# A recommendation network's last layers: one batch half finished ahead of the other's turning, and products that wait part by part

**Profile.** How to read it: one execution, slowest core, us unless ns; L and a number is a source line. 1 busy time by engine, 2 the same in 40 slices (tenths; PEclk the granted TensorE clock), 3 DMA queues, 4 the chain that set the end, 5 groups by cost and what they waited for, 6 DMA issues and landing times. The chain is left out here.

```text
span 3095.6 us, 38959 instructions
## 1 busy us (share of the span) xinstructions
PE 2960.3 (96%) x15084; PEld 2438.2 (79%) x15084; DVE 1346.5 (43%) x1975; ACT 1078.4 (35%) x1571; POOL 1041.3 (34%) x499
## 2 busy tenths in 40 slices
PE   8999999999999999999979999969999989999997
PEld 7787788878778778888858888857788778887785
DVE  2104344300110344330046665654545446999963
ACT  2112232212211223221232332332334335888852
POOL 4444444444444444444433333322525310000100
PEclk9999999999999999999989999988999999999999
DMA  4222223343332222333331011032354353333610
GB/s 171 99 102 96 92 98 116 108 171 127 108 113 96 101 92 92 122 102 124 120 136 43 30 42 42 3 112 85 129 195 176 124 185 129 109 123 100 217 69 14
DMA packets 129903, 333.50 MB, mean 108 GB/s; under 512 B 16114, under 2 KB 64242, under 8 KB 118516
## 3 DMA queue, kind: packets, MB, share of 16 engines
q1 hardware_dynamic: 119764, 282.46, 26.3%
q0 software_dynamic: 10016, 49.35, 4.7%
HBM read 263.09 MB, written 68.69 MB: 107 GB/s over the span
## 5 line engine op out<-in xcount | busy, mean ns | idle before, releaser
L248 POOL TENSOR_TENSOR w_lo<-raw,w_hi 128x1024 fp32r<-128x1024 f32 x272 | 656.8, 2415 | 880.8 <-ACT w_hi L212 880.8
L212 ACT ACTIVATE w_hi<-raw 128x1024 fp32r<-128x1024 f32 x272 | 288.6, 1061 | 1151.1 <-PE acc L283 1140.3
L281 PE MATMUL acc<-w_hi,a_hi 128*128 128x512 f32 x1152 | 457.2, 397 | 26.4 <-DVE a_lo L310 15.8
L282 PE MATMUL acc<-w_lo,a_hi 128*128 128x512 f32 x1152 | 450.6, 391 | 0.0
L283 PE MATMUL acc<-w_hi,a_lo 128*128 128x512 f32 x1152 | 450.4, 391 | 0.0
L281 PEld LDWEIGHTS acc<-w_hi,a_hi 128*128 128x128 f32 x1152 | 217.3, 189 | 82.2 <-issue 16.2
L283 PEld LDWEIGHTS acc<-w_hi,a_lo 128*128 128x128 f32 x1152 | 217.2, 189 | 46.5
L282 PEld LDWEIGHTS acc<-w_lo,a_hi 128*128 128x128 f32 x1152 | 217.5, 189 | 43.2
L579 PE MATMUL qk_acc<-s_hi,qk_hi 128*128 128x512 f32 x512 | 205.5, 401 | 23.1 <-POOL s_lo L546 19.6
L281 PE MATMUL acc<-b_hi,w_hi 128*128 128x512 f32 x512 | 203.3, 397 | 1.8 <-DVE hid_i L357 1.8
L581 PE MATMUL qk_acc<-s_hi,qk_lo 128*128 128x512 f32 x512 | 202.6, 396 | 0.0
(11 more groups left out here) (353 smaller groups left out, 6396.2 us busy)
## 6 DMA issues: line engine op xcount, KB each, us to landing
raw<-enc_w SPq DMA_DIRECT2D x272, 512.0 KB, 3.4
s_raw<-s_t SPq DMA_DIRECT2D x32, 1024.0 KB, 7.2
a_t<-a_out SPq DMA_DIRECT2D x64, 512.0 KB, 4.6
a_in_sb_shared<-a_t POOLq DMA_DIRECT2D x32, 1024.0 KB, 5.2
late_w<-piece SPq DMA_DIRECT2D x18, 512.0 KB, 5.3
hid_r<-x_t SPq DMA_DIRECT2D x8, 1024.0 KB, 9.1
s_t<-hid_r SPq DMA_DIRECT2D x32, 256.0 KB, 3.6
s_t<-hid_i SPq DMA_DIRECT2D x32, 256.0 KB, 3.7
```

The lines of the kernel that those rows point to most:

```text
L212: act.activation(w_hi[:, u % 2], raw[:, u % 2], ACT.Copy).then_inc(w_hi_done, 1)
L248: pool.tensor_tensor(w_lo[:, u % 2], raw[:, u % 2], w_hi[:, u % 2], ALU.subtract).then_inc(raw_free, 1)
L281: pe.matmul(acc[t][:, :], s_hi, m_hi, start=(k == 0), stop=False)
L282: pe.matmul(acc[t][:, :], s_hi, m_lo, start=False, stop=False)
```

**Timings so far.**

| what | value |
|---|---|
| median of three runs | 3099.55 us |
| the profiled execution, and its span | 3097.36 us, 3095.6 us |
| TensorE busy over the span | 2960.3 us (96%) |
| TensorE busy, granted clock, 3030 to 3040 us | 10.00 of 10 us, 1.00 |
| the same, 3040 to 3050 us | 5.10 of 10 us, 0.95 |
| the same, 3050 to 3060 us | 7.79 of 10 us, 0.54 |
| the same, 3060 to 3070 us | 9.13 of 10 us, 1.00 |
| the same, 3070 to 3080 us | 8.98 of 10 us, 1.00 |
| the same, 3080 to 3095.6 us | 10.20 of 15.6 us, 0.89 |
| first half's last layers: first product, activation of the second result | 3057.50 us, 3064.06 us |
| second half's `top`: first product may start, last row read | 3066.77 us, 3077.92 us |
| step from one product to the next in `top` (chain of waits) | 0.23 us |
| the same in `last_layers` at 3084.43 us | 0.43 us |

**Computes.**

```python
mr = sup_r @ meas_Mr.T - sup_i @ meas_Mi.T
mi = sup_r @ meas_Mi.T + sup_i @ meas_Mr.T
amp = jnp.sqrt(mr ** 2 + mi ** 2)
z = gelu(_ln(amp @ post_W.T + post_b, post_g, post_be))      # 1024 x 512 ("post")
h = jnp.concatenate([z, r_x], axis=1)
h = jnp.maximum(h @ W_top1 + b_top1, 0.0)                    # 1024 x 512 ("top")
h = jnp.maximum(h @ W_top2 + b_top2, 0.0)                    # 1024 x 256 ("last layers")
y = h @ W_top3                                               # 1024 x 1
```

**Change tried.** Three things. First, TensorE and ScalarE take the first half's `last_layers` ahead of the second half's turning and Gelu. Second, VectorE makes the low parts of the first half's `top` result ahead of the second half's layer norm. Third, `top` and `last_layers` no longer wait for all four low parts: their first product waits for the low part of each k just before its three matmuls. The work is the same.

```diff
--- before.py
+++ after.py
@@ -1551,8 +1551,8 @@
             gelu(0)
             last_amp_high()
             top_high(0)
+            last_layers(0)
             gelu(1)
-            last_layers(0)
             top_high(1)
             last_layers(1)
 
@@ -1565,9 +1565,12 @@
                     mm = pe.transpose(turn[i % 2][:, t * P:(t + 1) * P], src(t), ident)
                 mm.then_inc(turned, 1)
 
-            def product(bank, terms, done):
+            def product(bank, terms, done, low=None):
+
 
                 for i, (s_hi, s_lo, m_hi, m_lo) in enumerate(terms):
+                    if low is not None:
+                        pe.wait_ge(lo_done, low + i)
                     pe.matmul(bank, s_hi, m_hi, start=(i == 0), stop=False)
                     pe.matmul(bank, s_hi, m_lo, start=False, stop=False)
                     mm = pe.matmul(bank, s_lo, m_hi, start=False, stop=(i == len(terms) - 1))
@@ -1647,7 +1650,7 @@
                     pe.wait_ge(mi_done, u - 1)
                 product(bank(acc_c), meas(1, 0) + meas(0, 1), c_done)
 
-            def layer(kind, half, x_hi, x_lo, m_hi, m_lo, ts):
+            def layer(kind, half, x_hi, x_lo, m_hi, m_lo, ts, low=None):
 
                 for t in ts:
                     r = ROW[kind, half, t]
@@ -1658,7 +1661,8 @@
                     if (kind, half, t) == ("post", 1, 0):
                         pe.wait_ge(mr_done, LAST_U + 1)
                     product(acc_a[r % 2][:, :], [(x_hi[:, k, t * P:(t + 1) * P], x_lo[:, k, t * P:(t + 1) * P],
-                                                  m_hi[:, k, :], m_lo[:, k, :]) for k in range(DK)], row_done)
+                                                  m_hi[:, k, :], m_lo[:, k, :]) for k in range(DK)], row_done,
+                            low if t == ts[0] else None)
 
             def post(half, ts=range(TPH)):
                 pe.wait_ge(post_in, 32)
@@ -1679,8 +1683,7 @@
 
             def top(half):
                 pe.wait_ge(top1_in, 32)
-                pe.wait_ge(lo_done, TURN["z", half] + DK + 2)
-                layer("top", half, z_hi, z_lo, top1_hi, top1_lo, range(TPH))
+                layer("top", half, z_hi, z_lo, top1_hi, top1_lo, range(TPH), TURN["z", half] + 3)
 
             def turn_top(half):
                 pe.wait_ge(row_out, ROW["top", half, TPH - 1] + 1)
@@ -1690,14 +1693,14 @@
             def last_layers(half):
                 pe.wait_ge(top2_in, 32)
                 pe.wait_ge(cols_in, 48)
-                pe.wait_ge(lo_done, TURN["h", half] + DK + 2)
                 if half == 0:
                     pe.wait_ge(b_out, LAST_U + 1)
                 else:
                     pe.wait_ge(h2_done, half * 2)
                 for j in range(2):
                     product(acc_b[j][:, :], [(top2_hi[:, k, j * P:(j + 1) * P], top2_lo[:, k, j * P:(j + 1) * P],
-                                              h_hi[:, k, :], h_lo[:, k, :]) for k in range(DK)], h2_acc)
+                                              h_hi[:, k, :], h_lo[:, k, :]) for k in range(DK)], h2_acc,
+                            TURN["h", half] + 3 if j == 0 else None)
 
                 if half == 0:
                     pe.wait_ge(mi_done, LAST_U + 1)
@@ -2004,8 +2007,8 @@
             last_amp_low()
             top(0)
             add_bias(1, range(3, TPH))
+            top_low(0)
             layer_norm(1)
-            top_low(0)
             gelu_low(1)
             top(1)
             top_low(1)
```

**After the run.** Run time stayed within half a per cent, down by 0.3%.

| | before | after |
|---|---|---|
| median, lowest and highest of seven runs each | 3099.55 us (3098.70 to 3100.03) | 3090.29 us (3086.65 to 3091.11) |
| span of the profiled execution | 3095.6 us | 3089.1 us |

The ratio after to before is 0.997, with a 95% interval of 0.9961 to 0.998: the kernel is 9.3 us faster, and the interval leaves 6 to 12 us.

A forecast was written before the change was run, and what follows sets the result against it. The last 52 us, where TensorE alternates with short steps of other engines, bound the change. Gains of 5.4 to 6.6 us early, 1.5 in the tail and up to 1.3 more were summed to about 7.3: 3092.2 us, range 3090.1 to 3094.4.

The forecast's parts named there:

- The term of the tail: Second half's last layers start behind the last turning, 3082.1 not 3083.67: 1.5 us, up to 1.3 more without half-speed products.
- one step of the early stretch: Second half's `top` waits in its first row for the last low part, 6.8 to 7.9 us after turning starts.
- the part that the clock was to play in the tail: Up to 1.3 us more gained if the half-speed products in the second half's last layers vanish.
- The low parts ahead of the layer norm: First half's low parts done at 3045.2, its last turning near 3047.1; the 3.6 us norm ends at 3052.2.
- The first half's last layers run at 0.23 us a product: 24 products end near 3052.6; after activation and final product TensorE is free at about 3055.4 for the second half's turning.
- `top(1)` starts behind the fourth turning: Second half's `top` may begin near 3060, against 3066.77 before.
- The way to a slower time: First half's last layers at 0.43 us a product take 10.3 us; `top` starts near 3065, kernel ends near 3101 us.

**Why the prediction was right, and where its sizes were off.**

The change made the kernel 9.3 us faster (3099.55 to 3090.29 us); 7.3 us, to 3092.2 us, had been forecast, in a range of 3090.1 to 3094.4 that holds the measured time near its lower end. The direction and the main mechanism were right. The term of the tail was too small, one step of the early stretch went another way, and the part that the clock was to play in the tail is not shown. The sum was loose as well: its terms, 5.4 to 6.6 us early and 1.5 to 2.8 us in the tail, add up to 6.9 to 9.4 us, and the 7.3 us that it named lie near the low end. That the 8.48 us of the traces lie inside is in part luck, since 1.40 us of them are the clock in the one profile of before.

The main cause: the second half's `top` no longer stands behind the first half's last layers, and its products start before its low parts are complete. Counted from the read of the second half's last `post` row, `top(1)`, the second half's `top`, starts at 16.39 us instead of 22.94, and its last row is read at 28.88 us instead of 34.16, a gain of 5.28 us. It takes the order and the part-by-part waits together: the new order alone made this stretch 35.11 us, 0.95 us longer than before, and the waits alone left it at 34.19. The rest, 3.20 us, is gained behind the last `top` row, and there the waits act by themselves (15.60 to 12.41 us with them alone); 1.80 us of it are shown to be the wait, 1.40 us are the clock. The changed kernel's stretches sum to 8.48 us; the timed 9.3 us lie 0.8 us over that, within an interval of 6 to 12 us.

Step by step:

- **The low parts ahead of the layer norm bring the first half's last turning forward; it is done 3.3 us after that read.** Right: 3.31 us. With the low parts put back behind the norm the kernel took 3093.86 us instead of 3090.29, and the stretch grew by 3.69 us, for a norm forecast at 3.6 us; the closeness of these two is in part luck, since a low clock made the turning start 4.90 us later and a full clock in `top(1)` gave 1.2 us back.
- **The first half's last layers run at 0.23 us a product and TensorE is free for the second half's turning 11.6 us after the read.** Right: the turning starts at 11.46 us. It hangs on the part waits more than the prediction saw. With the full wait back in this one layer, TensorE started it 1.82 us later, the clock was at half behind that wait, and the products at 0.43 us cost another 1.62 us; the kernel took 3093.24 us.
- **`top(1)` starts behind the fourth turning, near 16.2 us.** Right: 16.39 us. With the full wait there, it started at 19.03 us and the kernel took 3093.14 us.
- **`top(1)` waits in its first row for the last low part, so the stretch ends 5.4 to 6.6 us earlier, by how long the clock is low.** Just missed, 5.28 us, and the step that missed is this wait. The last low part was ready 7.42 us after the start of the turning, inside the forecast's 6.8 to 7.9, and TensorE did not wait for it: the clock had fallen in the fourth turning, the first six products of `top(1)` took 0.41 to 0.43 us instead of 0.23, which is 1.2 us, and the first product that needed the low part came 0.93 us after it. With the low parts put back behind the norm the clock stayed at 1.00 there, and TensorE did wait, until 6.99 us after the start of the turning. The Trainium skill, page "TensorE: Matmul & The Clock Gate", section "What's actually happening", says that the clock follows how busy TensorE has recently been and knows two rates; the trace agrees, with a granted clock of 1.00 and 0.50 around these products.
- **The tail gains 1.5 us by the earlier start, and up to 1.3 more if its slow products vanish.** This is the term that was mis-sized, since a sum of 7.3 us leaves little room for its second part: the tail gained 3.20 us. With the wait put back in the tail alone it was 14.20 us against 12.40, so the wait is worth 1.80 us. The other 1.40 us are the clock: before, the first six products took 0.43 us or more, and in two kernels with the same full wait and the same idle time (1.6 us) they took 0.23 us (the order alone, 14.23 us, and the wait put back in the tail, 14.20 us). So the slow products of the profile of before did vanish, but they vanish without the change too; it is not shown that the change removed them, and how often the kernel before meets them is open.
- **The way to a slower time, 3101 us, by products at half clock between the short steps.** It did not come with the whole change. Its time does not follow from its steps either: turning at 3060, the last low part 7.9 us later and 39 products at 0.23 us end near 3076.9, ahead of the 3077.92 us of before. Something like it is what the order alone shows, with the full waits kept: products at 0.43 us behind both waits, and 3099.09 us against 3098.26 of before, no gain.

What stays open: the 0.8 us between the traces and the timed medians. The kernel before took 3098.26 and 3098.33 us in the later runs, and against these the changed kernel is 8.0 us faster, so the gap may be no more than the spread of the medians. The changed kernel's runs spread over 4.5 us (3086.65 to 3091.11), and the unchanged code ahead of the stretch ended between 3042.7 and 3045.7 us in the eight profiles, so a difference below a microsecond can't be given to a cause here. Each kernel has one profile, and that of the order alone was its fastest execution of ten (3097.16 us, median 3099.09); its stretches sum to 0.4 us less than those of before while its median is 0.8 us more, so its usual tail may be slower than 14.23 us.

**What to carry to other kernels.**

Moving work ahead of a wait pays only if that work has no wait of its own: here the new order gained nothing until its two layers could start on the part of their input that was ready. So an order change and finer waits should be judged together, and also each alone: here the sum of the single effects (-0.95 and 0 us in the early stretch) said nothing about the pair (5.28 us). And a wait of 1.6 to 1.8 us ahead of a row of products can cost nearly twice its length when the clock is low behind it (1.82 us of wait, 3.22 us in all).

**What the runs showed of the hardware.**

- Two profiled kernels had the full wait ahead of the first half's last layers and TensorE idle for 1.57 and 1.61 us there. In both the granted clock was at 0.50 in the microseconds behind it (0.53 in the first of them in one) and the first eight products took 0.43 us or more; where the late start alone was 1.82 us, this cost 1.62 us on top. In the three kernels with the same order and no such wait the same layer ran at 0.23 us from its first product, at a granted clock of 1.00.
- The same idle time before the tail's products (1.57 to 1.62 us) was followed by the low clock in one profile of three, so its length alone does not decide. The Trainium skill, page "TensorE: Matmul & The Clock Gate", section "What's actually happening", says that the number of slow matmuls at the start of a kernel varies from run to run of that kernel. These were three kernels with the same sequence there, in one profile each, and they varied by six products or none, 1.4 us; whether one of them varies so by itself no run here shows.
- The transposes follow the same clock. In the kernel before, eight took 1.03 us at a granted clock of 1.00, and eight took 1.97 us at 0.50, after 4.90 us of idle time, so turning between two layers is itself nearly twice as slow where the clock is low:

```profile
3043.56 1.03 PE L1565 MATMUL f_turn<-ident,row 128*128 128x128 f32 x8
...
3049.49 1.97 PE L1565 MATMUL f_turn<-ident,row 128*128 128x128 f32 x8 [4.90 <-DVE h_lo L1971]
```
